# Half of a pairwise interaction's row sums moved from ScalarE to VectorE, one instruction for 16 sums

## The chip, the cores and the metric

The kernel runs on one core of a Trainium2 chip. The metric is device time in microseconds (us), the median of several executions. One further execution was profiled; the rows below come from it.

## The reference

For a batch of 1024, 32 fields each give an embedding of 64 numbers (a row of a table, chosen by an id). For each of the 496 pairs of fields (p, q) a weight matrix K of 64x64 gives one number, and the 496 numbers with 16 dense inputs go through a small tower:

```
e  = stack([tbl_f[ids[:, f]] for f in range(32)], axis=1)       # (1024, 32, 64)
kp = einsum('bpj,ipj->bpi', e[:, ROW], kernel)                  # 496 pairs
z  = sum(kp * e[:, COL], axis=-1)                               # (1024, 496)
h  = maximum(concat([z, dense_ctx], 1) @ W_top1 + b_top1, 0)    # 512
h  = maximum(h @ W_top2 + b_top2, 0)                            # 256
y  = h @ W_top3                                                 # (1024, 1)
```

## The kernel before

The batch is cut into 4 blocks of 256, each block into two sub-blocks (SUBS) of 128. Two fields form a tile, so there are 16 tiles. GpSimd gathers the rows of a tile with four indirect DMAs (line 416), TensorE transposes them (line 621), ScalarE copies them to `rows` (line 489). Three early tiles are looked up by matmuls instead.

The pairs are worked off in pieces. A piece is a set of matmuls into one place of `u_ps` (1024 f32 a partition, URING = 3 places in a ring) and one multiply of 128x1024 by VectorE. There are two kinds:

- A double (48 a block; TensorE line 664, or 671 for fields within a tile): fields lie on partitions, batch on the free axis. VectorE multiplies into `prod` (lines 584, 587), and TensorE sums over partitions into `z_ps` by matmuls with `sel` (lines 698, 704, called add_up), two doubles to a quad.
- A pass (14 a block; TensorE line 685): the 128 batch rows of one sub-block lie on partitions, fields times embedding on the free axis. Pass j covers two tiles, `2 + 2 * (j // 2)` and the next, for sub-block `j % 2` (`pass_of`). VectorE multiplies into `pass_prod` (line 595; CRING = 3 buffers), and ScalarE sums each of the 16 stretches of 64 with an activation that has an accumulator output into one column of `z_nat` (line 501).

When a block's passes are summed, TensorE transposes its `z_nat` (`fold`, line 651) and ScalarE copies the result to `zT` (line 514). The tower's products (lines 745, 765, 773) come at the end.

The order of the pieces is made on the host by `Plan`, from the tiles' expected arrival. Every fourth double ends a burst. There the plan adds a pass if its tiles are there and fewer than CRING passes are open, and a second one if then fewer than two are open. Behind these come a tile pair's transposes, if the gathers are in by then, then the z sums of two quads and, where due, the fold. Where no double is left, the plan transposes first and adds one pass behind the transposes. A pass is open until its 16 sums have been handed to ScalarE's queue; `add_sums` hands out 4 or 6 of them for each piece appended, beginning with the piece two behind the pass. All engines walk the same `PLAN.order`; semaphores tie them:

- a piece on TensorE waits for the multiply three pieces before it (`prod_ready`);
- a pass's multiply waits for ScalarE's sums of the pass three before it (`pass_summed`), as it writes the same buffer;
- the fold waits for all sums of its block, the dense inputs and the copied tiles.

Of the kernel before, what the change touches and what calls it, by code (L numbers as in the profile page):

```python
# [12 lines left out]
BLOCKS = BATCH // SIZE  # L13
# [19 lines left out]
ND = len(DOUBLES)  # L33
# [4 lines left out]
NP = len(IN_PASSES) // 2 * SUBS  # L38
SUMS = 16
# [18 lines left out]

def pass_row(tile, bank, field):

    return 8 * (tile - 2) + 4 * bank + field


def tile_of(d):
# [4 lines left out]
def pass_of(j):  # L69

    return 2 + 2 * (j // SUBS), j % SUBS


URING, PRING, CRING, RING, LANES = 3, 8, 3, 8, 8
# [67 lines left out]
class Plan:  # L142
# [41 lines left out]
    def pass_there(self):  # L184
        b, j = divmod(self.passes, NP)
        return b < BLOCKS and len(self.open) < CRING and rows_needed(b, pass_of(j)[0] + 1) <= len(self.done)
# [29 lines left out]
    def append(self, what):  # L216
        self.order.append(what)
        self.before.append(self.here)
        self.here = []
        self.behind.append([])  # L220
        self.quads.append(range(0))
        self.sums.append([])
        self.folded.append(None)
        self.now += PIECE
        self.through.append(self.now + PIECE)
        self.mark()
        self.add_sums(6 if len(self.open) == CRING or self.doubles >= (BLOCKS - 1) * ND else 4, 2)

    def mark(self, quads=0):
        self.marks.append((self.now, len(self.order), quads or self.marks[-1][2]))  # L230
# [33 lines left out]
    def add_pass(self):  # L264

        b, j = divmod(self.passes, NP)
        self.append((b, None, j))
        self.open.append([len(self.order) - 1, b, j, 0])
        self.passes += 1

    def add_sums(self, count, distance):
        while count > 0 and self.open and self.open[0][0] <= len(self.order) - 1 - distance:
            n, b, j, first = self.open[0]
            end = min(SUMS, first + count)
            count -= end - first
            self.sums[-1].append((b, j, first, end))
            self.open[0][3] = end
            if end == SUMS:
                self.open.pop(0)
                if j == NP - 1:  # L280
                    self.summed.append(len(self.order))


PLAN = Plan()
# [6 lines left out]
def tower(nc, ids, first_ids, tables, kern, dense, w1, b1, w2, b2, w3, out):  # L291
    f32, f32r, u32 = mybir.dt.float32, mybir.dt.float32r, mybir.dt.uint32
    ALU, ACT = mybir.AluOpType, mybir.ActivationFunctionType
    with ExitStack() as ctx:
        def sb(name, shape, dt=f32):
            return ctx.enter_context(nc.sbuf_tensor(name, shape, dt))
# [4 lines left out]
        def sem(name):  # L301
            return ctx.enter_context(nc.semaphore(name))
# [9 lines left out]
        pass_prod = sb("pass_prod", [P, CRING, 2, 2, SIZE])  # L312
        z_nat = sb("z_nat", [P, 2, SUBS, P])
# [14 lines left out]
        def cols_of(b):  # L328
            return slice(b * SIZE, (b + 1) * SIZE)
# [40 lines left out]
        transposed, rows_ready, by_self_in = sem("transposed"), sem("rows_ready"), sem("by_self_in")  # L370
        k_in = [sem(f"k_in{n}") for n in range(TILES)]
        u_ready, prod_ready, summed, z_out = sem("u_ready"), sem("prod_ready"), sem("summed"), sem("z_out")
        z_zero, pass_summed, z_transposed, zT_out = sem("z_zero"), sem("pass_summed"), sem("z_transposed"), sem("zT_out")
        dense_in = [sem(f"dense_in{b}") for b in range(BLOCKS)]
        w1_in, w2_in, small_in = sem("w1_in"), sem("w2_in"), sem("small_in")
        h1_ps_ready, h1_ready, h2_ps_ready, h2_ready = sem("h1_ps_ready"), sem("h1_ready"), sem("h2_ps_ready"), sem("h2_ready")
# [105 lines left out]
        def _(act):  # L482
# [9 lines left out]
            def add_along(b, j, first, end):  # L492

                tile, s = pass_of(j)
                if first == 0:
                    act.wait_ge(prod_ready, AT[b, None, j] + 1)
                for x in range(first, end):
                    bank, t, field = x // 8, x // 4 % 2, x % 4
                    row = pass_row(tile + t, bank, field)
                    of = pass_prod[:, (b * NP + j) % CRING, bank, t, field * EMBED:(field + 1) * EMBED]  # L500
                    op = nc.scalar.activation(of, of, ACT.Copy, accum_out=z_nat[:, b % 2, s, row:row + 1])  # L501
                if end == SUMS:
                    op.then_inc(pass_summed, 1)
# [50 lines left out]
        @block.vector  # L554
        def _(dve):
            nc.vector.memset(one_line, 1.0).then_inc(one_line_ready, 1)
            nc.vector.memset(sel[:], 0.0).then_inc(sel_zero, 1)
            nc.vector.memset(z_nat[:], 0.0).then_inc(z_zero, 1)
            dve.wait_ge(one_line_ready, 1)
            nc.vector.tensor_copy(one_row[:], one_line).then_inc(one_row_ready, 1)  # L560
            dve.wait_ge(sel_zero, 1)
            nc.vector.memset(sel[0:EMBED, 30:31], 1.0).then_inc(sel_ready, 1)
            nc.vector.memset(sel[EMBED:P, 31:32], 1.0).then_inc(sel_ready, 1)

            dve.wait_ge(small_ids_in, 16)
            for t in range(PRODUCTS):
                part = slice(2 * SIZE * t, 2 * SIZE * (t + 1))
                nc.vector.tensor_copy(id_row[:, part], small_ids[:, part]).then_inc(id_row_ready, 1)
            dve.wait_ge(row_number_ready, 1)
            for n in range(PRODUCTS * CHUNKS):  # L570
                t, c = divmod(n, CHUNKS)
                dve.wait_ge(ids_copied, t + 1)
                nc.vector.tensor_scalar(ones[n], id_numbers[:, t], row_number[0:PART, c:c + 1], None, ALU.is_equal).then_inc(ones_ready, 1)

            def multiply_double(n, b, d):
                u, a = u_ps[:, n % URING], b * ND + d
                to = prod[:, a % PRING]
                dve.wait_ge(u_ready, n + 1)
                if a >= PRING:
                    dve.wait_ge(summed, (a - PRING) // 2 + 1)  # L580
                one, two = DOUBLES[d]
                if two is not None:
                    by = rows[:, one[1]:two[1] + 1:two[1] - one[1], cols_of(b)]
                    nc.vector.tensor_tensor(to, u, by.unsqueeze(1).to_broadcast([P, 2, 2, SIZE]), ALU.mult).then_inc(prod_ready, 1)  # L584
                else:
                    dve.wait_ge(by_self_in, 64 * (SELFS.index((b, d)) + 1))
                    nc.vector.tensor_tensor(to, u, by_self.rearrange("p s b n -> p b s n"), ALU.mult).then_inc(prod_ready, 1)  # L587

            def multiply_pass(n, b, j):
                u, k = u_ps[:, n % URING], b * NP + j  # L590
                dve.wait_ge(u_ready, n + 1)
                if k >= CRING:
                    dve.wait_ge(pass_summed, k - CRING + 1)
                by = nat01[:, b % 2, pass_of(j)[1]].rearrange("p t n -> p (t n)").unsqueeze(1).unsqueeze(1)
                nc.vector.tensor_tensor(pass_prod[:, k % CRING], u, by.to_broadcast([P, 2, 2, SIZE]), ALU.mult).then_inc(prod_ready, 1)  # L595

            for n, (b, d, j) in enumerate(PLAN.order):
                if d is not None:
                    multiply_double(n, b, d)
                else:  # L600
                    multiply_pass(n, b, j)

        @block.tensor
        def _(pe):
# [37 lines left out]
                op.then_inc(transposed, 1)  # L642

            def fold(b, tiles):
                pe.wait_ge(pass_summed, (b + 1) * NP)
                pe.wait_ge(dense_in[b], 16)
                pe.wait_ge(rows_ready, tiles)
                if b > 0:
                    pe.wait_ge(zT_out, b)
                for s in range(SUBS):  # L650
                    op = nc.tensor.transpose(t_ps[:, 0, s, :], z_nat[:, b % 2, s, :], ident[:])  # L651
                op.then_inc(z_transposed, 1)
# [62 lines left out]
            for n, (b, d, j) in enumerate(PLAN.order):  # L715
                for m, count in PLAN.before[n]:
                    fill(n, PLAN.fill[m])
                    if m in BY_PRODUCT:
                        look_up(m)
                    else:  # L720
                        transpose(m, count, folds)
                    tiles += count
                needed = tile_of(d) if d is not None else pass_of(j)[0] + 1
                while k_here < needed:
                    k_here += 1
                    pe.wait_ge(k_in[k_here], 16)
                if d is not None:
                    interact(n, b, d)
                else:
                    interact_pass(n, b, j)  # L730
                for m, count in PLAN.behind[n]:
                    transpose(m, count, folds)
                    tiles += count
                for quad in PLAN.quads[n]:
                    add_up(quad)
                if PLAN.folded[n] is not None:
                    fold(PLAN.folded[n], tiles)
                    folds += 1
# [87 lines left out]
```

## Time and profile before

| | us |
|---|---|
| median of 3 runs (418.21 to 418.90) | 418.58 |
| profiled execution | 417.51 |
| its span | 415.7 |

| engine | busy us | share of the span |
|---|---|---|
| TensorE (PE) | 403.5 | 97% |
| VectorE (DVE) | 296.9 | 71% |
| ScalarE (ACT) | 252.4 | 61% |
| GpSimd (POOL) | 237.3 | 57% |

The span reaches from the first to the last recorded instruction of the profiled execution; 1.8 us lie around it. PEld is TensorE's loading of weights, which overlaps its matmuls. A busy share is a mean over the start (gathers), the stretch of bursts and the tower.

### The profile page before, as it was taken

How to read it: one execution, taken by the hardware profiler on the slowest of the kernel's cores; microseconds unless marked ns; L12 is line 12 of the kernel's file. 1: busy time of each engine (PE TensorE's matmuls, PEld its weight loads, DVE VectorE, ACT ScalarE, POOL GpSimd, SP SyncE). 2: the span in 40 equal slices, each digit the busy share in tenths (PEclk: the TensorE clock that was granted, in tenths of full speed). 3: DMA queues.
4: the chain of work that ended last, by engine and by line, in shares of the span. 5: the costliest groups of instructions: out<-in, count | busy, mean ns of one | idle time of the engine just before them, and what ended most of it. 6: DMA issues, size and time to landing. Idle time of an engine off the chain costs nothing.

```text
span 415.7 us, 10154 instructions
## 1 busy us (share of the span) xinstructions
PE 403.5 (97%) x3421; PEld 254.8 (61%) x3421; DVE 296.9 (71%) x281; ACT 252.4 (61%) x1862; POOL 237.3 (57%) x251
## 2 busy tenths in 40 slices
PE   7957999999999999999999999999999999999997
PEld 4646565757676575667757576666756565654442
DVE  6457788787968879787979888787878878840000
ACT  3137877858569685872786885719979567102221
POOL 6877777777776757777776777677767200000000
DMA  6464754131191111311121113111211020000000
GB/s 174 140 190 139 258 143 120 26 80 28 27 227 33 25 21 30 78 27 26 36 70 25 26 27 77 27 24 28 76 28 28 15 50 2 2 2 0 2 0 1
DMA packets 18266, 24.31 MB, mean 58 GB/s; under 512 B 6387, under 2 KB 11767, under 8 KB 17958
## 3 DMA queue, kind: packets, MB, share of 16 engines
q1 hardware_dynamic: 10406, 15.64, 12.7%
q0 software_dynamic: 7808, 8.01, 10.1%
q8 instruction: 28, 0.46, 0.4%
q14 instruction: 24, 0.20, 0.1%
HBM read 19.44 MB, written 0.00 MB: 47 GB/s over the span
## 4 chain that ended last, share of the span: by engine, by line
PE 91%; POOL 6%; issue 2%; DMA 1%; ACT 0%
PE u_ps L664 40%; PE z_ps L698 14%; PE u_ps L685 12%; PE z_ps L704 7%; PE u_ps L745 7%; POOL nat L416 6%; PE t_ps L621 4%; PE u_ps L765 3%; PE u_ps L671 2%; DMA nat<-tbl,ids_sb 1%; DMA ids_sb<-ids 1%; PE t_ps L651 0%; PE u_ps L773 0%; ACT y_sb L552 0%
## 5 line engine op out<-in xcount | busy, mean ns | idle before, releaser
L416 POOL DMA_INDIRECT nat<-tbl,ids_sb x244 | 236.2, 968 | 88.3 <-issue 56.1
L584 DVE TENSOR_TENSOR prod<-u_ps,rows 128x1024 f32<-128x1024 f32 x184 | 213.3, 1218 | 54.3 <-PE u_ps L664 52.0
L501 ACT ACTIVATE pass_prod<-pass_prod 128x64 f32<-128x64 f32 x896 | 214.3, 243 | 24.7 <-DVE pass_prod L595 24.7
L664 PE MATMUL u_ps<-rows,k_sb 64*128 64x256 f32 x1472 | 174.5, 384 | 0.0
L501 ACT ACTIVATION_READ_ACCUMULATOR pass_prod<-pass_prod 128x1 f32 x896 | 169.2, 189 | 0.0
L664 PEld LDWEIGHTS u_ps<-rows,k_sb 64*128 64x128 f32 x1472 | 138.1, 187 | 45.1 <-DVE pass_prod L595 13.4
L595 DVE TENSOR_TENSOR pass_prod<-u_ps,nat 128x1024 f32<-128x1024 f32 x56 | 67.3, 1216 | 8.9 <-PE u_ps L685 8.9
L685 PE MATMUL u_ps<-k_sb,rows 64*128 64x256 f32 x448 | 61.8, 394 | 0.6 <-ACT rows L489 0.6
L698 PE MATMUL z_ps<-prod,sel 128*32 128x512 f32 x512 | 61.6, 598 | 0.0
L489 ACT ACTIVATE rows<-t_ps 128x512 f32<-128x512 f32 (+1 forms) x38 | 19.6, 515 | 60.9 <-PE t_ps L621 54.6
L685 PEld LDWEIGHTS u_ps<-k_sb,rows 64*128 64x128 f32 x448 | 40.6, 186 | 14.7 <-DVE prod L584 9.6
L704 PE MATMUL z_ps<-prod,sel 128*32 128x256 f32 x512 | 30.7, 382 | 0.0
L698 PEld LDWEIGHTS z_ps<-prod,sel 128*32 128x32 f32 x512 | 13.4, 109 | 27.1 <-issue 24.8
L745 PE MATMUL u_ps<-zT,rows 128*128 128x512 f32 x64 | 27.7, 594 | 0.0
L621 PE MATMUL t_ps<-ident,nat 128*128 128x128 f32 x122 | 21.4, 289 | 6.5 <-DMA nat<-tbl,ids_sb 6.5
L621 PEld LDWEIGHTS t_ps<-ident,nat 128*128 128x128 f32 x122 | 12.7, 141 | 19.7 <-issue 11.5
L704 PEld LDWEIGHTS z_ps<-prod,sel 128*32 128x32 f32 x512 | 15.1, 109 | 12.4 <-issue 2.7
L745 PEld LDWEIGHTS u_ps<-zT,rows 128*128 128x128 f32 x64 | 12.1, 190 | 15.2 <-issue 15.2
L543 ACT ACTIVATE k_sb<-u_ps,b_sb 128x512 f32<-128x512 f32 x8 | 5.5, 687 | 22.4 <-PE u_ps L745 22.4
L765 PE MATMUL u_ps<-k_sb,rows 128*128 128x512 f32 x32 | 13.9, 592 | 0.0
L587 DVE TENSOR_TENSOR prod<-u_ps,by_self 128x1024 f32<-128x1024 f32 x8 | 9.8, 1220 | 5.1 <-PE u_ps L671 5.1
L765 PEld LDWEIGHTS u_ps<-k_sb,rows 128*128 128x128 f32 x32 | 6.1, 190 | 7.7 <-issue 7.7
(44 smaller groups left out, 72.7 us busy)
## 6 DMA issues: line engine op xcount, KB each, us to landing
by_self<-rows SPq DMA_DIRECT2D x32, 128.0 KB
nat<-tbl,ids_sb POOLq DMA_INDIRECT x244
k_sb<-kern SPq DMA_DIRECT2D x3, 768.0 KB, 4.1
k_sb<-kern SPq DMA_DIRECT2D x2, 640.0 KB, 3.7
k_sb<-kern SPq DMA_DIRECT2D x1, 1152.0 KB, 5.2
k_sb<-kern SPq DMA_DIRECT2D x2, 512.0 KB, 4.2
rows<-w SPq DMA_DIRECT2D x1, 1024.0 KB
rows<-tbl SPq DMA_DIRECT2D x4, 224.0 KB
```

The lines of the kernel that those rows point to most:

```text
L416: pool.indirect_dma_start(nat_of(m, n)[:, h * EMBED:(h + 1) * EMBED], None, tables[f], bass.IndirectOffsetOnAxis(ids_sb[:, col:col + 1], 0 ...
L489: nc.scalar.activation(rows[:, tile:tile + count, cols_of(b)], t_ps[:, 0:count].rearrange("p t n c -> p t (n c)"), ACT.Copy).then_inc(rows ...
L501: op = nc.scalar.activation(of, of, ACT.Copy, accum_out=z_nat[:, b % 2, s, row:row + 1])
L584: nc.vector.tensor_tensor(to, u, by.unsqueeze(1).to_broadcast([P, 2, 2, SIZE]), ALU.mult).then_inc(prod_ready, 1)
L595: nc.vector.tensor_tensor(pass_prod[:, k % CRING], u, by.to_broadcast([P, 2, 2, SIZE]), ALU.mult).then_inc(prod_ready, 1)
L621: op = nc.tensor.transpose(t_ps[:, t, s, :], nat_of(m + t, s), ident[:])
L664: op = nc.tensor.matmul(u[:, h, :], k_sb[part, k_of(d), side, :], rows[part, tile, cols_of(b)], start=True, stop=True)
L685: op = nc.tensor.matmul(u_ps[:, n % URING, h, t, :], rows[part, first + t, at:at + P], k_sb[part, k].rearrange("p s n -> p (s n)"), start= ...
L698: op = nc.tensor.matmul(z_ps[32 * k:32 * k + 32, :, :], sel[:, 30 - 2 * slot:62 - 2 * slot], prod[:, (a + k // 2) % PRING, k % 2], start=s ...
L704: op = nc.tensor.matmul(z_ps[32 * k:32 * k + 32, 0, :], sel[:, 30 - row:62 - row], prod[:, (a + k // 2) % PRING, k % 2, side], start=slot ...
L745: op = nc.tensor.matmul(h_ps(n), w1_sb[:, r * (HID1 // P) + m, :], zT[:, r, cols], start=r == 0, stop=r == ZROWS - 1)
L765: op = nc.tensor.matmul(h_ps(8 + n), w2_sb[:, g * (HID2 // P) + m, :], h1T(g, cols), start=g == 0, stop=g == HID1 // P - 1)
```

## The change

The passes of the first sub-block (even j) stay with ScalarE. Those of the second (odd j) are summed by VectorE: behind the multiply, one `tensor_reduce` reads the 1024 products and writes 16 sums to neighbouring columns of `z_nat`. For that `pass_row` numbers the 16 rows of a pass in the order of the buffer (the host lays the tower's weights out by the same function). The reduction waits for its own multiply, and from the third block on for the fold two blocks before. A multiply waits for `pass_summed` only where the pass three before it is ScalarE's. The fold waits for both engines' sums. In the plan only ScalarE's passes count as open, 4 of their sums are handed out for each piece if more than one is open and 3 otherwise, and the fold is due a fixed 8 pieces plus 3 behind the block's last pass.

```
 def pass_row(tile, bank, field):
-    return 8 * (tile - 2) + 4 * bank + field
+    return 16 * (tile // 2 - 1) + 8 * bank + 4 * (tile % 2) + field
...
+def by_scalar(j):
+    return pass_of(j)[1] == 0
...
-        self.add_sums(6 if len(self.open) == CRING or self.doubles >= (BLOCKS - 1) * ND else 4, 2)
+        self.add_sums(4 if len(self.open) > 1 else 3, 2)
...
         self.append((b, None, j))
-        self.open.append([len(self.order) - 1, b, j, 0])
+        if by_scalar(j):
+            self.open.append([len(self.order) - 1, b, j, 0])
+        elif j == NP - 1:
+            self.summed.append(len(self.order) + 8)
...
             if end == SUMS:
                 self.open.pop(0)
-                if j == NP - 1:
-                    self.summed.append(len(self.order))
...
             def multiply_pass(n, b, j):
                 u, k = u_ps[:, n % URING], b * NP + j
                 dve.wait_ge(u_ready, n + 1)
-                if k >= CRING:
-                    dve.wait_ge(pass_summed, k - CRING + 1)
+                if k >= CRING and by_scalar((k - CRING) % NP):
+                    dve.wait_ge(pass_summed, (k - CRING) // 2 + 1)
                 by = ...
                 nc.vector.tensor_tensor(pass_prod[:, k % CRING], u, by..., ALU.mult).then_inc(prod_ready, 1)
+                if not by_scalar(j):
+                    first, s = pass_of(j)
+                    row = pass_row(first, 0, 0)
+                    if b >= 2:
+                        dve.wait_ge(z_transposed, b - 1)
+                    dve.wait_ge(prod_ready, n + 1)
+                    nc.vector.tensor_reduce(z_nat[:, b % 2, s, row:row + SUMS], pass_prod[:, k % CRING].rearrange("p h t (f n) -> p (h t f) n", f=4),
+                                            mybir.AxisListType.X, ALU.add).then_inc(pass_reduced, 1)
...
             def fold(b, tiles):
-                pe.wait_ge(pass_summed, (b + 1) * NP)
+                pe.wait_ge(pass_summed, (b + 1) * NP // 2)
+                pe.wait_ge(pass_reduced, (b + 1) * NP // 2)
                 pe.wait_ge(dense_in[b], 16)
```

## Rows read from the trace of the kernel before

**Rows 1.** The page's first part: busy us, share of the span, instructions.
```profile
PE 403.5 (97%) x3421; PEld 254.8 (61%) x3421; DVE 296.9 (71%) x281; ACT 252.4 (61%) x1862; POOL 237.3 (57%) x251
```

**Rows 2.** The chain that ended last: shares of the span by line.
```profile
by line: PE u_ps L664 39.9%; PE z_ps L698 14.3%; PE u_ps L685 12.5%; PE z_ps L704 7.1%; PE u_ps L745 6.7%; POOL nat L416 5.6%; PE t_ps L621 4.2%; PE u_ps L765 3.3%; PE u_ps L671 2.0%; issue 1.7%; DMA nat<-tbl,ids_sb 0.9%; DMA ids_sb<-ids 0.
```

**Rows 3.** Busy time by stretch: us, engines with instructions, granted clock, DMA share, GB/s.
```profile
36.98:370.38 333.40, 333.40 (x3129) 217.48 (x3129) 275.98 (x240) 231.23 (x1784) 209.12 (x222) 1.00 0.23 55
370.38:415.70 45.32, 42.78 (x113) 18.47 (x112) 0.00 (x0) 9.01 (x14) 0.00 (x0) 1.00 0.00 1
```

**Rows 4.** Groups by line: count, busy us, mean ns, idle before them.
```profile
L501 ACT ACTIVATE pass_prod<-pass_prod 128x64 f32<-128x64 f32 x896 | 214.3, 243 | 24.7 <-DVE pass_prod L595 24.7
L584 DVE TENSOR_TENSOR prod<-u_ps,rows 128x1024 f32<-128x1024 f32 x184 | 213.3, 1218 | 54.3 <-PE u_ps L664 52.0 <-issue 2.3
L501 ACT ACTIVATION_READ_ACCUMULATOR pass_prod<-pass_prod 128x1 f32 x896 | 169.2, 189 | 0.0
L595 DVE TENSOR_TENSOR pass_prod<-u_ps,nat 128x1024 f32<-128x1024 f32 x56 | 67.3, 1216 | 8.9 <-PE u_ps L685 8.9
L562 DVE MEMSET sel<- 64x1 f32 x1 | 0.1, 59 | 0.0
```

**Rows 5.** Waits: us in total, times, longest us.
```profile
DVE prod L584 <- PE u_ps L664: 52.0, 43, 2.0
PE t_ps L621 <- DMA nat<-tbl,ids_sb: 6.5, 4, 1.9
```

**Rows 6.** Chain in order of time (start us, us, what): passes behind transposes.
```profile
48.24 0.86 PE u_ps L685 x8
...
67.63 0.37 PE t_ps L621 x2
68.00 1.06 PE u_ps L664 x8
69.06 1.73 PE u_ps L685 x16
```

**Rows 7.** The same view, two bursts, the second with two passes.
```profile
149.79 0.59 PE t_ps L621 x4
150.38 1.85 PE z_ps L698 x16
152.23 3.65 PE u_ps L664 x32
155.89 1.00 PE u_ps L685 x8
156.89 1.85 PE z_ps L698 x16
158.74 3.65 PE u_ps L664 x32
162.40 2.13 PE u_ps L685 x16
```

**Rows 8.** VectorE and ScalarE in order of time in the first burst.
```profile
153.34 4.62 DVE L584 TENSOR_TENSOR prod<-u_ps,rows 128x1024 f32<-128x1024 f32 x4 [1.35 <-PE u_ps L664]
157.88 1.22 DVE L595 TENSOR_TENSOR pass_prod<-u_ps,nat 128x1024 f32<-128x1024 f32 x1
159.13 0.26 ACT L501 ACTIVATE pass_prod<-pass_prod 128x64 f32<-128x64 f32 x1 [2.33 <-DVE pass_prod L595]
159.38 0.24 ACT L501 ACTIVATE pass_prod<-pass_prod 128x64 f32<-128x64 f32 x1
```

**Rows 9.** VectorE's 512-element group, and GpSimd waiting for itself at the start.
```profile
L573 DVE TENSOR_SCALAR rows<-prod,row_number 125x512 f32<-125x512 f32 x12 | 4.9, 482 | 1.4 <-ACT prod L521 1.4
1.19 0.64 POOL L392 TENSOR_SCALAR_AFFINE_SELECT ident<-ident 128x128 f32<-128x128 f32 x1 [0.24 <-POOL ident L390]
```

More of the change, by code:

```diff
@@ L372, in tower @@
         u_ready, prod_ready, summed, z_out = sem("u_ready"), sem("prod_ready"), sem("summed"), sem("z_out")
-        z_zero, pass_summed, z_transposed, zT_out = sem("z_zero"), sem("pass_summed"), sem("z_transposed"), sem("zT_out")
+        z_zero, pass_summed, pass_reduced, z_transposed, zT_out = sem("z_zero"), sem("pass_summed"), sem("pass_reduced"), sem("z_transposed"), sem("zT_out")
         dense_in = [sem(f"dense_in{b}") for b in range(BLOCKS)]
```

## The prediction

> **What bounds the kernel now.** I read the page's shares first, then the chain that ended last. TensorE is marked busy for 403.5 of 415.7 us [rows 1], and the chain stands on it almost throughout: the u products of lines 664, 671 and 685, the z sums of 698 and 704, transposes, and the tower's end [rows 2]. ScalarE's sums (line 501) are not in the chain at all. From 36.98 us on, once the first gathers are in, the chain never leaves TensorE until the tower starts at 370.38 us. In that stretch of 333.4 us VectorE is busy 276.0 us and ScalarE 231.2 us, with TensorE's granted clock at 1.00, its level of 2.4 GHz [rows 3]. So VectorE has 57 us to spare there in total. The 45.3 us behind it hold no work of VectorE and nothing that the change touches.
>
> TensorE's time in the stretch is mostly work, not waiting. A pass that waits for nothing takes 0.86 us [rows 6]. Line 685 holds 12.5% of 415.7 us in the chain [rows 2], 52.0 us; four of the 56 passes [rows 4] lie before 36.98 us, so 52 passes take 1.00 us each. Their waiting, 52 x 0.14 = 7.3 us, is the most that could be won in this stretch by better placed passes.
>
> Then the shape of one burst (four doubles, passes, the z sums of two quads), with its start as zero [rows 7, 8]. TensorE needs 3.65 / 4 = 0.913 us for a double. VectorE takes the first product up at 1.11 (153.34 - 152.23), then one every 1.135 us ((157.88 - 153.34) / 4), each lasting 1.216. The ring of products has three places, so a piece waits until VectorE has finished the piece three before it. The pass in fifth place waits for the second product, finished at 1.11 + 1.135 + 1.216 = 3.46. It goes on at 3.79, as its row lasts 0.14 longer than a free pass, so the way back costs 0.33. By the same steps a second pass right behind it starts at 3.46 + 1.135 + 0.33 = 4.93 and ends at 5.79: 2.14 us for the two, and the row of such a pair has 2.13. A pair thus waits 0.41 us, a single pass 0.14, and a pass or pair in a burst with a transpose in front of it hardly at all (0.86, and 1.73 for two) [rows 6].
>
> **ScalarE's part.** 28 of 56 passes leave it: 448 of 896 sums, each an activation and an accumulator read [rows 4], 0.24 us a sum in sequence (159.13 to 159.38 in the trace), 107 us. It buys nothing directly: none of VectorE's waits is for ScalarE's sums, the longest is for TensorE [rows 5], and the transposes' copies and z copies that share ScalarE's queue delay TensorE nowhere that I can find in the chain. I take 0.
>
> **VectorE's part.** It gains 28 instructions that read 128x1024 f32 from SBUF and write 16 sums. None is in the trace. The nearest row by size and engine is the multiply, 1.216 us. From below: 512 elements took 0.48 us in a tensor-scalar of this engine; with about 0.15 us of that as fixed cost (1.216 - 1024 / 960) the rest doubles, 0.82 us. From above: the multiply's 1.216 plus 16 outputs at the engine's shortest instruction, 0.059 us each, 2.16 us [rows 4, 9]. I take 1.22, as the multiply has the same count of elements, and keep both ends. The reduction also waits for its own multiply to end, which successive multiplies don't: they overlap by 0.08 us. ScalarE started 0.03 us behind the multiply that ended at 159.10 [rows 8]; a wait of GpSimd on itself took 0.24 us [rows 9]. I take 0.05, nearer to the row that starts from VectorE. The reduction then adds 0.08 + 0.05 + 1.22 - 0.08 = about 1.27 us to VectorE: 28 x 1.27 = 36 us, of 57 spare. So VectorE doesn't become the bound as a whole, and what counts is where the 36 us fall. Behind the waiting reduction stand the next multiplies, and behind those TensorE's ring.
>
> The Trainium skill, "VectorE: DVE Perf Modes", section "The perf-mode tier table", caps a tensor_reduce at one element a cycle, against the 0.82 us end; its section "The TRN2 errata" would give an SBUF operation of this size 58 + 1024 cycles, an estimated 1.13 us. No run here shows the operation. By that estimate the time would come out some 0.9 us below my sum.
>
> After a pair: the sixth product starts at 1.11 + 5 x 1.135 = 6.79 and ends at 8.00, the reduction frees VectorE at 8.00 + 0.05 + 1.22 - 0.08 = 9.19. TensorE ends the pair at 5.79 and the z sums (1.85) at 7.64, and the next burst's first product is there at 8.75. It is taken 0.44 late. The fourth double of that burst needs it back: 9.19 + 1.216 + 0.33 - 7.64 = 3.10 instead of 2.74, a loss of 0.36 us. If two transposes (0.59 us [rows 7]) lie in front of the z sums, or in front of the fourth double, the loss is nil: that is the cover, and 0.36 is its price.
>
> **The order.** ScalarE's queue of open passes now holds first sub-blocks only, so the limit of three open passes and of fewer than two for a second pass seldom holds a pass back. Following the planner's rules, with the transposes left where they are, passes come as soon as their tiles do, mostly as pairs: about 18 plain pairs (4, 4, 5, 5 in the four blocks), the rest in bursts with transposes, against 8 pairs and some 22 waiting singles now. My count of now is 8 x 0.41 + 22 x 0.14 = 6.4 us; the 7.3 us also contains about 0.2 for each pass between a transpose and its double, alike in both. After: 18 x 0.41 = 7.4 us for the pairs, 9 x 0.36 = 3.2 us for bursts that follow a reduction without cover, and 0.7 us for one burst of three passes in block 1. Together 11.3 us, 4.9 us more than now.
>
> **Other edits.** The renumbered rows of z change no instruction's size. A multiply now waits for ScalarE only if the pass three before it is a first sub-block; that one was issued at least a burst earlier and takes 16 x 0.24 = 3.9 us, under a burst's 6.5. If that fails, VectorE stalls by the rest, under 1 us a time. The reduction's wait for z_transposed asks for a fold a whole block back. The fold itself now waits 8 pieces plus 3 behind the last pass, where 16 sums at three a piece are long done; in the last block it still stands near the last doubles and costs its 0.4 us once, as now. No DMA is moved, and gathers follow TensorE's progress, so they are not earlier or later to it. Before 36.98 us TensorE waits for gathers (4 waits, 6.5 us in all [rows 5]) and VectorE has idle time for two reductions. All of these: 0.
>
> The sum: the profiled execution took 417.51 us, 415.7 of them the span. 417.5 + 4.9 = 422.4. It lies 1.1 us under the median of the runs, 418.58, so for a median 423.5 us.
>
> **Rivals.**
> First, VectorE becomes the bound: a reduction near 2.16 us. Without cover the delay rises from 0.44 to 1.38 us, with transposes as cover it becomes 0.79; ten bursts lose 0.94 more and eighteen about 0.7: 9.4 + 12.6 = 22 us on top, 445 us. For it: nothing in the trace shows 16 outputs in one instruction. Against it: 1024 elements cost 1.216 us in 240 multiplies of two lines [rows 4]. It decides from about 1.4 us on, where transposes no longer cover. In between, a self-wait of 0.25 us would give 426.5.
> Second, no change: a reduction near 0.82 us. VectorE is free at 8.80, level with 8.75, so the 3.2 us and most of the 0.7 go, and the pairs alone cost about 1.2 us: 419.8 us, or under 419.4 if two or three pairs fall into bursts with transposes.
> Third, faster: the freed placement moves passes into bursts whose transposes stand in front of the passes. For it: a pair there took 1.73 us, no wait at all. If all 7.3 us went, 411 us; if half did and VectorE's delays were covered by the same transposes, 415. It decides once more than 9 of the 18 pairs have that cover and fewer than three bursts come late. Against it: tiles arrive in twos, each in a burst of its own, and the passes that they allow mostly come one burst later.
>
> **How the numbers follow.** The forecast, 421 to 426.5 us: 0.59. VectorE the bound, 427 to 445: 0.13. No change, 417.7 to 419.4: 0.13. Faster, 411 to 417.7: 0.15. About 0.2%, 0.8 us, is what a measurement of this kernel can tell from no change. Faster 0.15, same 0.13, slower 0.72. The range takes in the no-change case, the edge of the faster one and the lower part of the bound case: 417.5 to 430.
>
> **What would show it.** The reduction's group at 1.1 to 1.3 us x28, VectorE busy about 34 us more; ScalarE's line at x448 and still out of the chain; line 685 mostly in rows of 16 records lasting 2.1 us; behind a pair without transposes a burst of four doubles lasting about 4.0 us instead of 3.65; VectorE's idle time before line 584 falling from 54 us [rows 4] to around 25. I am wrong if the reduction takes over 1.4 or under 1.0 us, if the order shows few pairs, or if new waits for ScalarE or for gathers appear.

## The result and the profile after

The changed kernel takes 421.61 us (median of 9 runs, 419.76 to 422.87) against 418.47 for the kernel before (10 runs), a ratio of 1.0069 with a 95% interval of 1.0048 to 1.0089. It is slower by 3.1 us, and the interval leaves 2.0 to 3.7. The forecast was 4.9 us.

The page's first part, and then the groups by line, in the columns of [rows 1] and [rows 4]:

```profile
PE 404.9 (97%) x3421; PEld 253.9 (61%) x3421; DVE 329.9 (79%) x309; ACT 146.4 (35%) x966; POOL 237.4 (57%) x251
```

```profile
L590 DVE TENSOR_TENSOR prod<-u_ps,rows 128x1024 f32<-128x1024 f32 x184 | 213.0, 1217 | 24.4 <-PE u_ps L679 23.9
...
L507 ACT ACTIVATE pass_prod<-pass_prod 128x64 f32<-128x64 f32 x448 | 107.4, 243 | 61.0 <-DVE pass_prod L601 60.4
L601 DVE TENSOR_TENSOR pass_prod<-u_ps,nat 128x1024 f32<-128x1024 f32 x56 | 66.8, 1216 | 11.1 <-PE u_ps L700 9.0 <-ACT pass_prod L507 2.1
...
L608 DVE TENSOR_REDUCE z_nat<-pass_prod 128x16 f32<-128x1024 f32 x28 | 34.2, 1220 | 1.9
```

The reduction takes 1.220 us, 28 times, as VectorE's 33 us more show. ScalarE loses 106 us. VectorE's idle time before the doubles' multiplies falls from 54.3 to 24.4 us. The 2.1 us for which line 601 waits for ScalarE is one wait in the start, from 30.8 to 33.0 us; the next product that VectorE could have taken was there at 32.8.

The stretch of bursts, from the first burst behind tile 7 to the end of the last z sums, and the tower, in the columns of [rows 3]:

```profile
36.49:372.60 336.11, 335.06 (x3129) 217.32 (x3129) 307.81 (x268) 126.72 (x900) 209.45 (x222) 1.00 0.23 54
372.60:417.90 45.30, 42.77 (x112) 18.46 (x112) 0.00 (x0) 9.01 (x14) 0.00 (x0) 1.00 0.00 1
```

The stretch is 2.71 us longer than the 333.40 before; the tower is the same, and the start is 0.49 us shorter. So all of the loss in the profiled execution arises among the bursts, with VectorE 92% busy there.

Where the time is lost is seen in three places. First, a pair with nothing behind it but z sums. VectorE in order of time (start us, us, engine and line), and behind it the chain from the first late product on:

```profile
245.57 2.35 DVE L601 TENSOR_TENSOR pass_prod<-u_ps,nat 128x1024 f32<-128x1024 f32 x2
248.02 1.22 DVE L608 TENSOR_REDUCE z_nat<-pass_prod 128x16 f32<-128x1024 f32 x1
249.16 4.61 DVE L590 TENSOR_TENSOR prod<-u_ps,rows 128x1024 f32<-128x1024 f32 x4
```

```profile
249.16 1.23 DVE prod L590
250.38 0.04 issue
250.43 1.13 PE u_ps L679 x8
251.56 0.59 PE t_ps L635 x4
252.15 1.85 PE z_ps L713 x16
```

The chain leaves TensorE for VectorE here: the fourth double (250.43) waits for the first product, which the reduction held up until 249.16. From 239.92, where the pair's burst begins, to 252.15 the two bursts take 12.23 us; without the wait they would take 3.65 + 2.13 + 1.85 + 3.65 + 0.59 = 11.87 us. The loss is 0.36 us, what the prediction priced it at. The trace has three such places: here, behind 326.22 and behind 340.29.

Second, the same pair with transposes behind it, in the chain (start us, us, what):

```profile
157.75 2.13 PE u_ps L700 x16
159.89 0.59 PE t_ps L635 x4
160.47 1.85 PE z_ps L713 x16
162.32 3.65 PE u_ps L679 x32
```

The next four doubles take 3.65 us, as [rows 7] have it: the transposes cover the reduction.

Third, a place that the prediction does not have, block 1's doubles 12 to 15, in the chain:

```profile
139.07 2.79 PE u_ps L679 x24
141.86 0.60 PE t_ps L635 x4
142.46 0.02 issue
142.49 0.02 ACTq L491
142.50 0.04 issue
142.55 0.60 ACT rows L495
143.15 0.14 issue
143.29 1.13 PE u_ps L700 x8
```

Pass 8 stands behind the transposes of tiles 10 and 11, and it needs these tiles itself. TensorE waits 0.83 us for ScalarE's copy (0.60) and the way there and back. Before, an older pass stood in that place and filled the time of the copy, as the chain of the kernel before shows:

```profile
139.86 0.59 PE t_ps L621 x4
140.44 1.06 PE u_ps L685 x8
```

### The profile page after: what moved, and what is told of

The parts are those of the page before. It is cut to its first block, busy times and chain, and to the rows that moved or that the text cites. A ratio compares the mean times of both kernels' runs of the same rounds, so it can differ in the third digit from the quotient of the medians.

```text
span 417.9 us, 9275 instructions
## 1 busy us (share of the span) xinstructions
PE 404.9 (97%) x3421; PEld 253.9 (61%) x3421; DVE 329.9 (79%) x309; ACT 146.4 (35%) x966; POOL 237.4 (57%) x251
## 3 DMA queue, kind: packets, MB, share of 16 engines
q1 hardware_dynamic: 10406, 15.64, 12.9%
## 4 chain that ended last, share of the span: by engine, by line
PE 85%; DVE 4%; issue 4%; POOL 3%; DMA 3%; ACT 0%; DVEq 0%; ACTq 0%; POOLq 0%
PE u_ps L679 36%; PE z_ps L713 13%; PE u_ps L700 12%; PE z_ps L719 7%; PE u_ps L760 7%; PE t_ps L635 4%; POOL nat L422 3%; PE u_ps L780 3%; DMA nat<-tbl,ids_sb 2%; DVE prod L590 2%; PE u_ps L686 2%; DVE pass_prod L601 2%; DMA ids_sb<-ids 1%; PE t_ps L666 0%; PE u_ps L788 0%
## 5 line engine op out<-in xcount | busy, mean ns | idle before, releaser
L590 DVE TENSOR_TENSOR prod<-u_ps,rows 128x1024 f32<-128x1024 f32 x184 | 213.0, 1217 | 24.4 <-PE u_ps L679 23.9
L507 ACT ACTIVATE pass_prod<-pass_prod 128x64 f32<-128x64 f32 x448 | 107.4, 243 | 61.0 <-DVE pass_prod L601 60.4
L507 ACT ACTIVATION_READ_ACCUMULATOR pass_prod<-pass_prod 128x1 f32 x448 | 84.5, 189 | 0.0
L608 DVE TENSOR_REDUCE z_nat<-pass_prod 128x16 f32<-128x1024 f32 x28 | 34.2, 1220 | 1.9
```

The lines of the kernel that those rows point to most:

```text
L608: nc.vector.tensor_reduce(z_nat[:, b % 2, s, row:row + SUMS], pass_prod[:, k % CRING].rearrange("p h t (f n) -> p (h t f) n", f=4), mybir. ...
```

## The experiments

All ratios are to the kernel before, measured beside it on the same chip, with their 95% intervals in brackets. Beside them stands the stretch of bursts of the profiled execution: 333.40 us before, 336.11 changed. Where a kernel's first burst ran at a lowered clock, its own length at full clock (7.65 us with two passes) is put in, so that the stretches compare the same work.

**The order alone.** The reduction and the fold's wait for it are taken out of the changed kernel, so the sums of 28 passes are missing from its result.

```
-                if not by_scalar(j):
-                    ...
-                    nc.vector.tensor_reduce(z_nat[...], ...).then_inc(pass_reduced, 1)
...
-                pe.wait_ge(pass_reduced, (b + 1) * NP // 2)
```

> The changed kernel with its 28 reductions left out (the 28 passes of the second sub-blocks are multiplied and never summed); order, waits of the multiplies and ScalarE's part as changed. Theory (about half of the loss is the new order, half the reductions that have no cover): the stretch of bursts keeps the waits of pairs and the 0.9 us of pass 8 of block 1 behind its own transposes, and loses the three late fourth doubles (0.35 us each) and the 0.2 us behind the three passes in one burst: 1.4 us over the kernel before, 1.3 us under the changed kernel's 2.7 in that stretch, ratio about 1.003. Rival 1 (all of the loss is VectorE's work): equal to the kernel before. Rival 2 (all of it is the order): 2.7 us over it.

Measured: ratio 1.0050 (1.0022 to 1.0078), 417.49 us against 415.95. The stretch is 334.70 us, 1.30 over the kernel before. The same two bursts as above are, in this kernel's chain:

```profile
241.65 2.13 PE u_ps L691 x16
243.78 1.85 PE z_ps L704 x16
245.63 3.65 PE u_ps L670 x32
249.29 0.59 PE t_ps L627 x4
```

Without the reduction the four doubles take 3.65 us. So the reductions cost 336.11 - 334.70 = 1.41 us of the stretch and the order 1.30. The medians' interval can't tell 0.3 from 0.65% apart; the stretches can, as far as one execution of each goes (the changed kernel's, profiled a second time, came to 336.07).

**The reductions alone.** The planner is the old one; ScalarE gets only its half of the sums.

```
+PLAN.sums = [[which for which in sums if by_scalar(which[1])] for sums in PLAN.sums]
```

> The 28 reductions on VectorE, but the order of pieces, transposes and folds of the kernel before. Theory: only reductions without transposes behind them cost, and in that order these are pass 9 and pass 13 of block 1 and passes 11 and 13 of block 3, about 0.35 to 0.43 us each: 1.5 us over the kernel before, ratio about 1.0035. Rival 1 (all of the loss is VectorE's work, wherever it stands): 2.7 us over it, ratio 1.0065. Rival 2 (all of it is the order): equal to the kernel before.

Measured: ratio 1.0039 (1.0014 to 1.0064), 417.38 us. The stretch is 335.26 us, 1.86 over the kernel before. Where pass 13 of block 1 has no transposes behind it:

```profile
172.67 3.65 PE u_ps L679 x32
176.32 1.00 PE u_ps L700 x8
177.33 1.85 PE z_ps L713 x16
179.18 3.92 PE u_ps L679 x32
```

The burst after the reduction takes 3.92 us instead of 3.65. The losses lie at the four places that were named, and a fifth, 0.32 us, behind pass 7 of block 1; they add up to 1.7 us. The stretch of 335.26 leaves out a sixth: the first burst took 7.46 us instead of the 6.50 of a burst with one pass, because the reduction of pass 3 held VectorE until 35.9 us. That pass had been made late by tile 6's burst, which ran at a granted clock of 0.50 to 0.70 (29 to 33 us). With these 0.96 us the stretch would be 2.83 over the kernel before. The second rival falls either way: the reductions cost here too, and the new order is not needed for it. Against the first stand the places, and, just, the runs: its 1.0065 lies at the interval's upper end.

**ScalarE's relief alone.** The kernel before, with half of ScalarE's sums left out and made nowhere else; the waits for them go too.

```
+PLAN.sums = [[which for which in sums if by_scalar(which[1])] for sums in PLAN.sums]
...
-                if k >= CRING:
-                    dve.wait_ge(pass_summed, k - CRING + 1)
+                if k >= CRING and by_scalar((k - CRING) % NP):
+                    dve.wait_ge(pass_summed, (k - CRING) // 2 + 1)
```

> The order of the kernel before, with the sums of the second sub-blocks' passes left out on ScalarE and not made anywhere else (448 of 896 sums). Theory (ScalarE's sums delay nobody): equal to the kernel before within 0.2%, though 107 us of ScalarE's work are gone. Rival (ScalarE's queue delays the copies of transposes or of z): faster by 1 us or more.

Measured: ratio 0.9994 (0.9965 to 1.0022). To take 107 us from ScalarE is worth nothing that can be measured. The stretch is 334.72 us, 1.32 over the kernel before; 1.24 of it is one wait for a gather, at 45 us, and why that gather came late is open.

**Twice the reduction.** Each is made a second time.

```
+                    nc.vector.tensor_reduce(spare_sums[:], pass_prod[:, k % CRING]..., ALU.add)
                     nc.vector.tensor_reduce(z_nat[...], ...).then_inc(pass_reduced, 1)
```

> The changed kernel with each reduction made twice, the first time into a tile that nobody reads: 28 x 1.14 = 32 us more for VectorE. Theory (cover ends about 0.15 us beyond one reduction, so that nearly every second one delays the next burst by 0.9 to 1.5 us): 20 to 26 us over the changed kernel, 440 to 448 us. Rival (VectorE's spare time in the stretch, 27 us beside the one reduction, is used up first): about 5 us over the changed kernel, 427 us.

Measured: 445.09 us, ratio 1.0685 (1.0628 to 1.0742). The groups:

```profile
L609 DVE TENSOR_REDUCE spare_sums<-pass_prod 128x16 f32<-128x1024 f32 x28 | 34.2, 1220 | 1.9
L611 DVE TENSOR_REDUCE z_nat<-pass_prod 128x16 f32<-128x1024 f32 x28 | 33.8, 1209 | 0.0
```

28 x 1.14 = 32 us more work cost some 26 us (1.0685 less the changed kernel's 1.0069 is 6.2% of 415.95), although the first reductions left VectorE 336 - 308 = 28 us idle in the stretch. So idle time between bursts doesn't carry over here; what doesn't fit into the gap behind a burst delays the next one.

**Halves.** Each reduction is cut in two of 512 elements: one half behind the last multiply of a burst (two where transposes follow), the other behind the next burst.

```
+                if len(PLAN.quads[n]):
+                    for _ in range(2 if PLAN.behind[n] else 1):
+                        if halves:
+                            reduce_half(*halves.pop(0))
```

> The changed kernel with each reduction cut into two of 512 elements; one half is issued behind the last multiply of a burst (two where transposes follow), the other at the end of the next burst. Theory (a late reduction costs only what it reaches beyond VectorE's idle 0.8 us between two bursts; half a reduction takes about 0.6 us): the late fourth doubles are gone, the order's cost stays: 1.3 to 1.6 us over the kernel before in the stretch of bursts, 1.1 to 1.4 under the changed kernel, ratio about 1.0035. Rival (VectorE's total work counts, which grows by the second instruction): as the changed kernel or slower, ratio 1.007.

Measured: ratio 1.0030 (1.0004 to 1.0056); stretch 334.98 us, 1.13 under the changed kernel and within 0.3 of the order alone. VectorE at the same place:

```profile
245.14 2.34 DVE L603 TENSOR_TENSOR pass_prod<-u_ps,nat 128x1024 f32<-128x1024 f32 x2
247.59 0.69 DVE L615 TENSOR_REDUCE z_nat<-pass_prod 128x8 f32<-128x512 f32 x1
248.24 4.62 DVE L590 TENSOR_TENSOR prod<-u_ps,rows 128x1024 f32<-128x1024 f32 x4
252.78 0.68 DVE L615 TENSOR_REDUCE z_nat<-pass_prod 128x8 f32<-128x512 f32 x1
254.34 4.62 DVE L590 TENSOR_TENSOR prod<-u_ps,rows 128x1024 f32<-128x1024 f32 x4 [0.88 <-PE u_ps L695]
```

The reductions' busy time on VectorE rises, from 34.2 us (28 of 1.220) to 36.5 (56 of 0.678, which overlap a little), and the stretch falls: the place counts, not the total.

**Halves and the order mended.** A second pass is added only if four doubles are left.

```
-            if self.pass_there() and len(self.open) < 2:
+            if self.pass_there() and len(self.open) < 2 and (self.left() >= BURST or ...):
```

> As the kernel with halves, and the plan adds a second pass only if four doubles are left, so that an older pass stands between a tile pair's transposes and the double that needs them. Theory (the rest of the loss is the order's pairs and pass 8 of block 1 waiting for the copy of its own tiles, 0.86 us): 1.1 to 1.5 us under the kernel with halves, so within 0.5 us of the kernel before, ratio 0.999 to 1.001. Rival (the order costs through something else): as the kernel with halves, 1.0035.

Measured: ratio 0.9965 (0.9934 to 0.9995); stretch 333.54 us, 0.14 over the kernel before. In block 1 pass 7 now stands between the transposes and double 15:

```profile
142.64 0.59 PE t_ps L651 x4
143.23 1.06 PE u_ps L716 x8
144.29 0.91 PE u_ps L695 x8
```

So 1.44 us of the stretch go back with this edit, and with both causes taken away 0.14 us of the loss is left there. That the runs' ratio lies below 1 the stretch doesn't explain; the last experiment comes back to it.

**A quad in front of the passes.** In the kernel before, the z sums of the first quad go in front of the passes that end a burst.

```
+                for quad in PLAN.early[n]:      # the first of the two quads, behind the fourth double
+                    add_up(quad)
```

> The kernel before; in a burst that ends with passes TensorE makes the z sums of the first of its two quads before these passes instead of behind them (0.93 us), and nothing else changes. Theory (TensorE's waits for VectorE at the fifth and sixth piece, 0.14 and 0.27 us, are what is left to win, and any work of TensorE's in front of them fills them): 4 to 6 us faster if one more change between products and z sums costs nothing, ratio 0.986 to 0.990; about 1 us faster or none, ratio 0.998 to 1.000, if each of the 38 such changes costs TensorE the 0.15 us that a transpose's does. Rival (those waits are an artefact of how ends are modelled): no gain, and slower by the changes.

Measured: ratio 1.0139 (1.0104 to 1.0175), 425.21 us. The theory fell: the kernel is slower, as the rival had it. The chain:

```profile
157.23 3.65 PE u_ps L671 x32
160.89 0.99 PE z_ps L705 x8
161.88 1.06 PE u_ps L692 x8
162.95 0.99 PE z_ps L705 x8
163.94 3.65 PE u_ps L671 x32
```

The pass comes too late to wait for VectorE now, yet takes 1.06 us, not 0.86, and the two quads 1.98, not 1.85: 0.34 us for one more change from products to z sums and back, against 0.14 us of wait saved behind a single pass and 0.41 behind a pair. My guess of 0.15 us a change was too low. The rival's reason, that the waits are only an artefact of the trace, doesn't fit: 38 such changes at 0.34 us are 12.9 us, and the stretch, 340.34 us, grew by 6.9, so some 6 us of waits were won back. The Trainium skill, "TensorEngine Tiling (Array Packing)", section "Tiling Modes", says that a change of the tiling mode drains TensorE; products are 64x128 here and z sums 128x32, and these rows fit that. No run here changes the shapes alone.

**The same quad in the mended kernel.**

```
+                for quad in PLAN.early[n]:
+                    add_up(quad)
```

> The kernel with halves and mended order, with the same quad in front of the passes. Theory: the gain of that edit on the kernel before comes again or a little less, as pairs end earlier and leave VectorE less of a gap: ratio to the kernel before 0.987 to 0.993 if the change of work is free, about 1.000 if it isn't. Rival (with the reductions VectorE has no room left for it): 1.003 or more.

Measured: ratio 1.0128 (1.0083 to 1.0173), 425.02 us. The edit costs about the same here, 1.6% against 1.4%.

**The start.** In the profile of the order alone, TensorE's matmuls before and behind tile 7's transposes (start us, us, and in brackets idle before and what ended it), and stretches with the granted clock as third number from the end:

```profile
28.54 2.00 PE L670 MATMUL u_ps<-rows,k_sb 64*128 64x256 f32 x16
33.20 0.44 PE L627 MATMUL t_ps<-ident,nat 128*128 128x128 f32 x2 [2.66 <-DMA nat<-tbl,ids_sb]
33.57 5.41 PE L670 MATMUL u_ps<-rows,k_sb 64*128 64x256 f32 x32
```

```profile
34.00:36.00 2.00, 2.00 (x16) 1.64 (x14) 1.15 (x1) 2.00 (x18) 1.39 (x3) 0.61 0.33 72
36.00:38.00 2.00, 2.00 (x14) 1.66 (x12) 1.30 (x2) 0.92 (x8) 1.62 (x2) 0.53 0.74 203
```

Behind 2.66 us of idle time the granted clock averages 0.61 and then 0.53 (1.00 is its level of 2.4 GHz, 0.50 that of 1.2), and four doubles take 5.41 us instead of 3.73 in the same view. When the result above was taken, nine of the changed kernel's eleven executions had a mean clock of 0.991 or 0.992 and took 420.4 to 422.9 us; the two at 1.000 took 419.7 and 419.8. The new order has pass 3 of block 0 in front of tile 6's transposes, not of tile 7's, which makes this idle time longer (before: 1.69 us). Two kernels test it, the changed one again and one with that pass kept back:

```
-            if self.next_there() > self.now and self.pass_there():
+            if self.next_there() > self.now and self.pass_there() and (len(self.done), self.passes) != (6, 3):
```

> The changed kernel once more, as the measure for the next two on the same chip: ratio to the kernel before 1.005 to 1.009. Theory (start): more of its runs than of the kernel before's show a mean granted clock of 0.992 or less, as its fourth pass stands in front of the sixth tile's transposes instead of the seventh's and leaves TensorE idle for 2.4 to 2.7 us before the seventh, against 1.7.

> The changed kernel with one pass of the start back where the kernel before has it: pass 3 of block 0 behind double 3 and in front of tile 7's transposes. Everything behind 36 us is as changed. Theory (start): the mean granted clock over the runs rises to that of the kernel before, and the median falls by 0.4 to 1.2 us against the changed kernel. Rival (the start is bound by the gathers in any case, and clock and order have nothing to do with each other): the same clock and time as the changed kernel within 0.2%.

Measured: the changed kernel again 418.91 us, ratio 1.0085 (1.0048 to 1.0121); with the pass kept back 418.54 us, 1.0053 (1.0023 to 1.0084). The mean granted clock over the runs is 0.9962 before, 0.9954 changed, 0.9972 with the pass kept back, and 2 of the changed kernel's 8 runs are at 0.992 or less, against 1 of 24 before. Clock and time move as the theory has it, but the median fell by 0.37 us, short of the theory's 0.4 and within the rival's 0.2%, the two intervals overlap, and the profiled execution with the pass kept back also fell to the lower clock, behind 1.93 us of idle time. So the order's part in it is not settled. Both have the same stretch of bursts, 336.07 us.

**The mended kernel with that pass kept back.**

> The kernel with halves and mended order, with pass 3 of block 0 kept back too. In the stretch of bursts it should equal the kernel before within 0.3 us, and in the start too: ratio 0.997 to 1.000. If the time of the kernel with halves and mended order (ratio 0.9965) was a gain of the summing on VectorE, this one is at 0.996 or less.

Measured: 415.53 us against 416.38, ratio 0.9982 (0.9955 to 1.0010), stretch 333.52 us: no change from the kernel before that the runs can tell. So the 0.9965 of the mended kernel is not confirmed (the two intervals overlap): no gain of the summing on VectorE itself is shown, and no version is shown to beat the kernel before.

## Why the prediction was right, and where it was off

- What bounds the kernel: right. The chain stayed on TensorE but for the four places above, the tower kept its 45.3 us, and ScalarE's half was worth 0 (ratio 0.9994 with half of its sums gone).
- The reduction's price: right. 1.220 us measured against 1.22 taken from the multiply's row; it began 0.03 to 0.10 us behind its multiply (0.05 taken), and the next product followed 1.14 us after its start.
- The estimate by the Trainium skill's "VectorE: DVE Perf Modes", "The TRN2 errata", 58 + 1024 cycles of 0.96 GHz or 1.13 us for one reduction, was too low by 0.09 us; the same section says that this row comes out too low for a single operation. The trace agrees with the cap of one element a cycle in the Trainium skill's "VectorE: DVE Perf Modes", "The perf-mode tier table": from 512 to 1024 elements the time rises from 0.678 to 1.220 us, 1.06 ns an element, and a cycle of 0.96 GHz is 1.04 ns.
- An uncovered reduction costs 0.36 us: right where it happens (0.36, 0.35 and 0.36 us by the chain). The number of such bursts was off, three instead of nine. The planner made single passes of some pairs and put transposes behind other bursts; my hand order had left the transposes where they were. This term of 3.2 us measured 1.1; the count of such bursts is the step that failed.
- The burst of three passes: 0.7 us forecast; the burst behind it waited 0.37 us, 0.23 more than a single pass costs.
- The pairs: 18 at 0.41 us forecast. The order has eleven at 0.41, three at 0.23 (rows of 1.95 us, in bursts with a double within a tile), and two that wait hardly at all. The term of 7.4 us measured 5.2. But the sum gave single passes no wait, and nine of them still wait, 1.5 us together; and the count of now, 6.4 us, was too high (seven pairs at 0.41, one at 0.22, seventeen singles at 0.14 to 0.19, some 5.6). The two errors partly cancel. The order's forecast, 7.4 - 6.4 = 1.0 us, is 1.30 - 0.86 = 0.44 in the kernel with the order alone, without the pass named next.
- "All of these: 0" missed the pass behind its own tiles' transposes, 0.86 us over what such a place cost before. The mechanism, a pass that needs the copy just begun, was in none of the steps. VectorE's wait of 2.1 us for ScalarE in the start had been put under 1 us; no row of the chain shows a cost of it. Both are new waits for ScalarE, which the prediction had named as a sign of being wrong.
- The sum of 4.9 us (1.0 + 3.2 + 0.7) is 2.7 in the stretch of bursts of the profiled execution: 0.44 for the order, 1.1 for three uncovered reductions, 0.3 for what is left of the reductions' 1.41, and 0.86 for the pass that no step had. Without that pass the three forecast terms come to 1.85 us. So it is in part luck that the median, 421.61 us, came within the forecast's 421 to 426.5. By the medians the loss is 3.1 us. What lies between 2.7 and 3.1 is within the interval; the clock in the start may hold part of it, and that is not shown.
- The rivals: VectorE as the bound came true only when the reduction was made twice: 2.43 us in all cost 29 us over the kernel before, where 26 had been worked out for one of 2.16. No change fell with the reduction's 1.220 us. The faster case needed more than nine pairs in bursts with transposes in front; these waited little, as it said, but only two came to stand there.

## What to carry to other kernels

When work moves to an engine that is idle on average, compare it with the gap in which it will stand, not with the idle total: here, by the prediction's times, 1.27 us met a gap of 0.83 and made the next product 0.44 late, and the same work in halves fitted. A planner that is given a looser limit also changes the order of everything else, so cost the old order and the new one apart. A filler between a producer's transposes and its consumer must not need the same copy.

## What had not been expected of the hardware

One more change from 64x128 products to 128x32 sums and back on TensorE cost 0.34 us, more than the 0.14 us of wait that it filled behind a single pass. A reduction to 16 sums of 64 takes as long as a multiply of the same 1024 elements (1.220 against 1.216 us), though it reads one operand fewer. In the start, four doubles took 5.2 to 5.4 us instead of 3.7 where the granted clock fell behind an idle stretch of 1.9 to 3.0 us, but not in every execution: the profiled changed kernel kept 1.00 behind 2.38 us, and the kernel with halves behind 2.46.
